# Macaron block: row sums of the first attention body five units later, and 36 idle products ahead of the second expert layer

### Which function is being tuned?

```python
x = x + 0.5 * ffn(layernorm(x), ...)      # shared expert + routed experts
x = x + attn(layernorm(x), ...)
x = x + 0.5 * ffn(layernorm(x), ...)
# ffn, routed part
y_ts = out_r[flat_e, pos_c]               # one row for each token and pick
routed = (y_ts.reshape(N, TOPK, C) * w[:, :, None]).sum(axis=1)
# attn
scores = jnp.where(causal, q k^T * hd ** -0.5, -1e9)
local_out = softmax(scores) v
out = g * mem_out + (1.0 - g) * local_out
return out @ w_o.T
```

### What was edited?

In the first body the two `add_routed` move from units 3 and 4 to units 8 and 9, and `restats` from unit 6 to unit 10. TensorE runs 36 products into an unused bank before it waits for `dispatched` in the second expert layer.

```diff
--- before.py
+++ after.py
@@ -306,7 +306,7 @@
 
 
         TABLE_EARLY, TABLE_LATE, Y_CLEARS = 4, 2, 3
-        WARM, WARM_SUMS = 24, 18
+        WARM, WARM_SUMS, WARM_SCATTERS = 24, 18, 36
         EARLY_ROWS = 3
 
         block = ctx.enter_context(nc.Block())
@@ -1260,6 +1260,7 @@
 
             def body(b, u, first=False, last=False, pair=True, first_pair=False):
                 combines = b + 2 < B
+                s0 = 8 if first else 3
                 for n in range(UNITS):
                     U = UNITS * b + n
                     rowmax(b, n)
@@ -1276,11 +1277,11 @@
                         sigmas(b + 1, 1 - u)
                     if n == 5 and not last:
                         thirds_of(kT, k_ready, 1, b + 1)
-                    if 3 <= n < 5 and combines:
-                        add_routed(b + 2, n - 3)
+                    if s0 <= n < s0 + 2 and combines:
+                        add_routed(b + 2, n - s0)
                     if n == 4:
                         coefs(b)
-                    if n == 6 and combines:
+                    if n == (10 if first else 6) and combines:
                         restats(b + 2)
                     if n == 5 and not first:
                         residual(b - 1)
@@ -1535,6 +1536,7 @@
                     down(i, u)
 
                 if f:
+                    warm_up(WARM_SCATTERS, 2)
                     pe.wait_ge(dispatched, 16 * TOPK * NT)
                 warm_up(10 if f else WARM)
                 pe.wait_ge(w_loaded, 48)
```

### Where does the old version spend its time?

The page is one execution under the profiler, slowest core; times in us unless marked ns, Lnnn a source line. Parts: engine busy times, 40 slices in busy tenths (PEclk is TensorE's granted clock), DMA queues, the critical chain, the costliest instruction groups (busy, mean ns, idle before and its releaser), DMA issues.

```text
span 711.5 us, 12086 instructions
## 1 busy us (share of the span) xinstructions
PE 547.3 (77%) x3819; PEld 411.9 (58%) x3819; DVE 439.5 (62%) x1387; ACT 293.1 (41%) x681; POOL 341.0 (48%) x386
## 2 busy tenths in 40 slices
PE   3756899996673989999899999999876079998000
PEld 3643899883362564757667575767543059997000
DVE  5894354534655476787978788766652136564098
ACT  3662243440242465656555574756541014433000
POOL 5204777706642605237475670514646607777400
PEclk9966799998976999999999999999998579999655
DMA  9992578743465977775685845261222266774498
GB/s 348 372 326 79 147 236 243 229 145 95 120 154 112 278 219 217 250 201 192 163 268 173 271 151 147 83 164 57 107 76 105 104 197 207 253 213 146 152 421 327
DMA packets 78826, 137.77 MB, mean 194 GB/s; under 512 B 8256, under 2 KB 63872, under 8 KB 77056
## 3 DMA queue, kind: packets, MB, share of 16 engines
q1 hardware_dynamic: 63424, 89.60, 40.9%
q0 software_dynamic: 15360, 47.65, 20.4%
HBM read 69.77 MB, written 67.45 MB: 193 GB/s over the span
## 4 chain that ended last, share of the span: by engine, by line
PE 47%; DVE 24%; POOL 12%; issue 7%; DMA 5%; ACT 4%; POOLq 0%; ACTq 0%; SPq 0%; DVEq 0%
PE bank L1733 8%; PE bank L1507 6%; PE bank L1524 6%; POOL comb L536 4%; POOL ytab L563 4%; PE bank L1591 4%; PE bank L1498 4%; PE bank L1578 4%; POOL table L500 3%; PE bank L1568 2%; DVE negmax L1131 2%; DMA comb<-yslot,slot 2%; PE bank L1683 2%; PE bank L1514 2%; DVE comb L1116 2%
## 5 line engine op out<-in xcount | busy, mean ns | idle before, releaser
L768 ACT ACTIVATE Pr<-bank,negmax 128x128 f32<-128x128 f32 (+1 forms) x256 | 90.3, 420 | 143.9 <-DVE negmax L1131 143.8
L536 POOL DMA_INDIRECT comb<-yslot,slot x96 | 92.7, 966 | 48.1 <-issue 28.2
L500 POOL DMA_INDIRECT table<-xg,slot x84 | 85.5, 1018 | 41.2 <-issue 23.7
L522 POOL DMA_INDIRECT xg<-xtab,IDX x64 | 61.1, 955 | 58.8 <-DVE IDX L1032 39.4
L563 POOL DMA_INDIRECT ytab<-ysb,IDX x64 | 62.0, 968 | 38.2 <-DVE IDX L1045 19.7
L1578 PE MATMUL bank<-ident,Pr 128*128 128x128 f32 x384 | 60.5, 281 | 21.2 <-ACT Pr L768 21.0
L1131 DVE TENSOR_REDUCE negmax<-bank 128x2 f32<-128x512 f32 (+1 forms) x96 | 65.9, 686 | 17.6 <-PE bank L1571 16.7
L1524 PE MATMUL bank<-wdn,comb 128*128 (+1 forms) x256 | 62.5, 387 | 3.6 <-DVE ysb L1077 2.8
L1578 PEld LDWEIGHTS bank<-ident,Pr 128*128 128x128 f32 x384 | 46.1, 146 | 29.1 <-ACT Pr L768 26.8
L1733 PE MATMUL bank<-mems,rest_sigma 128*128 128x512 f32 x128 | 61.0, 599 | 2.4 <-ACT V L795 2.4
L1507 PE MATMUL bank<-wup,xdT 128*128 (+1 forms) x512 | 62.8, 278 | 0.0
(11 more groups left out here) (280 smaller groups left out, 1086.4 us busy)
## 6 DMA issues: line engine op xcount, KB each, us to landing
ytab<-zrow SPq DMA_DIRECT2D x16, 768.0 KB, 11.7
table<-zrow SPq DMA_DIRECT2D x8, 1316.0 KB, 12.6
xg<-table SPq DMA_DIRECT2D x16, 658.0 KB, 4.4
yslot<-ysb SPq DMA_DIRECT2D x16, 512.0 KB, 3.7
thirds<-part SPq DMA_DIRECT2D x16, 384.0 KB, 2.8
rows<-ytab SPq DMA_DIRECT2D x8, 768.0 KB, 9.4
wup<-w_up SPq DMA_DIRECT2D x1, 4096.0 KB, 18.4
comb<-ytab SPq DMA_DIRECT2D x4, 768.0 KB, 10.0
```

The costliest lines, as they stand in the source:

```text
L500: g.indirect_dma_start(out=table[:, :], out_offset=bass.IndirectOffsetOnAxis(slot[:, t, k:k + 1], 0), in_=rows_, in_offset=None).then_inc( ...
L522: g.indirect_dma_start(out=xg[gi % 2][:, e, 0:C + E], out_offset=None, in_=xtab[:, :], in_offset=bass.IndirectOffsetOnAxis(IDX[:, n:n + 1] ...
L536: g.indirect_dma_start(out=comb[:, t, k, :], out_offset=None, in_=yslot[:, :], in_offset=bass.IndirectOffsetOnAxis(slot[:, 2 * b + t, k:k ...
L768: last = a.activation(Pr[n % 2][:, w * i:w * i + w], bank[n % 2][:, w * i:w * i + w], ACT.Exp, bias=negmax[n % 2][:, i:i + 1])
```

### What were the times without the change?

| | |
|---|---|
| time, median of 3 | 716.0 us (715.21 to 716.03) |
| profiled execution, its own time | 713.99 us |
| its span in the profile | 711.5 us |
| busy: PE / DVE / ACT / POOL | 547.3 / 439.5 / 293.1 / 341.0 us |
| chain that ended last: PE / DVE / POOL / issue / DMA | 47% / 24% / 12% / 7% / 5% |
| granted TensorE clock at 540 to 542, 544 to 546, 550 to 553 us | 1.00, 0.50, 1.00 |
| granted TensorE clock at 220 to 230, 554 to 577 us | 0.50, 0.50 |
| landing of the last row of a batch after its gather, in the chain, at 175, 194 and 217 us | 2.73, 4.40, 6.66 us |

### Did it help?

The edit saved 1.6% of the run time.

The changed kernel takes 703.2 us, median of 4 runs (701.28 to 704.54), against 715.6 us of the kernel before in runs beside it (714.15 to 716.03). The ratio on record is 0.9844, 95% interval 0.9822 to 0.9865, which is 11.2 us less (9.7 to 12.7); the two medians by themselves lie 12.4 us apart, inside that interval. The profiled execution took 702.09 us and spans 699.7 us; before it was 711.5. Lines behind the diff have moved by one or two: L1499 is L1498 of before.

What follows compares the result with a forecast made beforehand. In the first body VectorE was held by a gather, and all else behind it. 716.0 - 12.5 (first body) + 1.4 (units 7 to 11) + 1.3 (later gathers) = 706.2 us, range 702.5 to 710.5.

Steps and rivals of the forecast that it cites:

- The wait: First body: VectorE waits 7.21 us for tile 1's rows, TensorE idles 9.16 us; in units 8 and 9 neither sum waits.
- The gain in the first body: First body: the v projection ends near 220.5 instead of 233.0 us, 12.5 us gained.
- The half clock as part of it: First body: TensorE resumes at half clock after 9.16 us idle; v projection 3.14 us against about 1.8.
- The price in units 8 to 10: First body, units 7 to 11, bound by TensorE: VectorE work added in three of them loses about 1.4 us.
- The later gathers of batch 3: Second body: gathers behind the statistics land at about 253.5, their sum is wanted at about 252; 1.3 us of stall.
- The rival: Second body: late gathers meet the zero stores, land 7 us late or more, ending at 717.5 us; slower given 0.04.
- The idle products: Before the scatter wait, second expert layer: 36 products end by about 563.5, clock falls again, ten products still 4.45 us; nothing counted.
- Should the clock hold, up to 3 us more come off.: Behind the scatter wait, second expert layer: if the clock stays up after the idle products, up to 3 us more saved, uncounted.
- the two prices: Given back: about 1.4 us in units 7 to 11 of the first body, 1.3 us of gather stall in the second.

### Why the forecast held, and which of its terms were off

The main cause of the measured 11.2 us (ratio 0.9844, interval 0.9822 to 0.9865) is that in the first attention body VectorE no longer stands still for a gather that has not landed: 6.2 us of the gain (4.0 to 8.4) remained when work of the size of the two sums was put back in units 3 and 4 without that wait. The other 5 to 6 us come from the place of this work: 4.3 us of it stood in front of row maxima that TensorE needed, and it brought TensorE's clock to half. (A body has 12 units, and each begins with a row maximum on VectorE that ScalarE and then TensorE's transposes wait for; a sum is one `add_routed`.) With the sums moved alone, and no idle products, the ratio is 0.9835; with the idle products alone it is 0.9996.

- **The wait (forecast: 7.21 us of VectorE's idleness go, and with them 9.16 us of TensorE's).** Right. In the changed kernel the sums in units 8 and 9 do not wait, and TensorE's idleness at that place is 0.63 us. With operations of the same size put back in units 3 and 4, but no gather to wait for, 6.2 us of gain remained: the wait, and not only the work's place, is the cause.
- **The gain in the first body (forecast: 12.5 us).** Right in size. By the row maximum of unit 7 it was 13.5 us. 0.8 us of that were there at unit 3 already, before any sum, where the q projection had run a little longer in the profile before (2.21 us for seven products against 1.89 for eight); that stretch varies from profile to profile and is no gain of the change. The rest is 7.2 of wait, 4.3 of the two sums' own time and 1.7 of clock (transposes 1.12 to 0.66, v projection 3.14 to 1.89), 13.2 us, of which 12.7 came.
- **The half clock as part of it (forecast: TensorE sits idle for 9.16 us and resumes at half clock).** Right in size: with the wait kept and TensorE given 38 idle products through it, the kernel became 2.3 us faster (ratio 0.9968, interval 0.9952 to 0.9984). But the half clock is no echo of the wait for the gather. In the profile before the clock fell at about 218.8 us, 0.9 us ahead of that idleness, behind the 1.93 us for which TensorE had waited for unit 4, held up by the first sum; and it fell in the same way when the wait was gone and only work of the sums' size stood there (v projection 2.98 us). It goes with the sums' place. The Trainium skill says in "TensorE: Matmul & The Clock Gate", section "HAM oscillation — how this bites in real kernels", that a wait for data can be long enough to let the clock fall, so that the work behind it starts slow. The trace agrees with the second half, 0.50 in every stretch from 220 to 232 us before and 1.00 from 216 to 220 us after; the fall itself lay ahead of the long wait here.
- **The price in units 8 to 10 (forecast: 1.4 us).** Measured 1.6 us, the step from 13.5 to 11.9 us between the maxima of units 7 and 11, but in other parts. The forecast gave each unit 3.15 us of TensorE and set against it 3.7 us of VectorE in the two units with a sum and 3.6 us in the one with the statistics, which makes 1.55 us and not 1.4. The two sums cost 0.7 and 0.5 us. The statistics took 1.6 us where 2.0 were counted, and their unit became no longer (3.09 us before, 3.05 after). The remaining 0.4 us were lost between the maxima of units 7 and 8, ahead of the first moved sum, and their cause was not looked for.
- **The later gathers of batch 3 (forecast: last landing at about 253.5, 1.3 us of stall).** They landed at 252.4 and VectorE waited 0.94 us; the lead went from 11.9 to 10.9 us. GpSimd needed 16.6 us where 15.8 were counted, but the last row landed 2.0 us behind the end of the last gather. The forecast set 2.7 us there, a figure that in the profile before counts from the start of the last gather (175.47 to 178.20), which itself takes 1.0 us; so that allowance was too long. (Its start at 234.6 and 15.8 us also make 250.4 for the end, not 250.8.) The rival, a landing 7 us late that takes the gain away, did not come.
- **The idle products (forecast: over by 563.5, clock falls again, ten products still 4.45 us, nothing counted).** Right in effect: 9.02 us of products, 8.36 us of idleness, then 4.45 us.
- **"Should the clock hold, up to 3 us more come off."** This step was wrong. With 66 products the clock did hold, the ten took 2.33 us, and the kernel was slower than with 36: ratio 0.9903 (0.9882 to 0.9924) against 0.9844. The transposes wait for a load that is issued when the scatters have landed; they began 4.1 to 4.3 us behind that moment in the profiles of all seven kernels, with the ten products at anything from 2.33 to 4.45 us, so faster products could not bring them forward. I had read the 4.45 us in front of the transposes as their cause, when a transfer of nearly the same length ran beside it. In the one profile of that kernel the clock then fell, behind gaps of 1.90 and 1.85 us on either side of the faster products, and stayed at half through some 16 us of full work.

The sum was 9.8 us, the measured gain 11.2 us by the ratio and 11.8 us by the two profiles' spans. Of the 2.0 us more in the profiles, 0.8 lie ahead of all moved work and 0.9 between the second body and the third group of the second layer, where their cause was not looked for; the first body's own gain was 12.7 us against 12.5, and the two prices came out even (2.7 us forecast, 2.6 measured). So the terms of the change were nearly right, and what the result has beyond them no run here ties to the change.

### What carries over to other kernels?

Where an in-order engine both feeds a pipeline and takes in late transfers, put the transfer's work behind the pipeline's, as many steps on as the landing is late: the wait disappears (here 7.2 us), and the work no longer stands in front of steps that another engine waits for (here 4.3 us of work and some 2 us of half clock). Then check what starts behind the moved work, and price its new distance to its own reader.

Before work is added to keep TensorE's clock up in front of a wait, look at what else is started by the event that ends the wait: if a load of the same length starts there, a faster start behind it only opens another gap.

### What did the runs show of the hardware?

The granted clock can stay at 1.2 GHz under continuous work: in the kernel with 66 idle products TensorE was busy all of the time from 568 to 584 us at 0.50, while behind the long wait of the first body it came back within about 4 us of work (228.92 to the stretch from 232, which shows 0.91). The Trainium skill says in "TensorE: Matmul & The Clock Gate", section "What's actually happening", that the throttled state is the default and activity releases it; the first body agrees; from 568 to 584 us in the kernel with 66 products the measurement says otherwise, and it decides.

And it fell where no single gap in front reached 2 us: in the kernel before at about 218.8 us and, with work of the sums' size put back in units 3 and 4, at about 216.9 us, each time behind a gap of 1.93 us; and with the 66 products at about 567.1 us, behind gaps of 1.90 and 1.85 us.
